# Rotary partner rows by DMA, and the second attention's preparation moved into the feed-forward before it

### What is the reference?

```python
def L0_attn(h):                      # H, NOPE, ROPE, VD = 16, 128, 64, 128
    q = (rmsnorm(h @ q_a_w.T, q_a_ln_w) @ q_b_w.T)       # latent 192
    q_nope, q_pe = split(q.reshape(B, S, H, 192))
    ckv, k_pe = split(h @ kv_a_w.T)                      # latent 64, rotary 64
    kv = rmsnorm(ckv, kv_a_ln_w) @ kv_b_w.T
    q_pe = q_pe * cos + rotate_half(q_pe) * sin          # rotate_half: [-x2, x1]
    k_pe = k_pe * cos + rotate_half(k_pe) * sin
    probs = softmax(where(causal, (q . k) * 192**-0.5, -inf))
    return (probs @ v) @ o_w.T

def L1_attn(x):                      # 16 heads of 16
    q, k, v = x @ Wq, x @ Wk, x @ Wv
    scores = (q @ k.T) * tril        # masked scores are 0, not -inf
    return (softmax(scores / 16.0) @ v) @ Wo

def L1_ffn(x):                       # ternary weights, groups of 64
    g, u = split(x @ ternary(w_gate_up).T)
    return rms_norm(silu(g) * u) @ ternary(w_proj).T

x = x + L0_attn(ln(x)) + L0_moe(ln(x))   # 8 experts, top 2, and a shared one
x = x + L1_attn(ln(x)) + L1_ffn(ln(x))
```

### What does the change do?

In the first attention the partner rows are no longer computed by TensorE: their weights leave the packed array, and VectorE multiplies the rotary rows of each query product by the (negated) sine into a tile `st`, from which two DMAs of 32 rows each write them, in swapped order, to `bt`. Pieces 4 and 7 of each pair become empty, and the lead of the pieces over the units grows from 6 to 7 steps. The load of the next pair's weights and of an expert's is issued between these copies.

In the last feed-forward, SyncE now loads the output weights and the triangle, ScalarE and VectorE split the weights, ScalarE runs one exponential at the end, and GpSimd centres the first sequence and zeroes the two value buffers in 16 memsets of 512 columns; the buffers lie in memory that the feed-forward has done with. The value windows are packed closer (4 x 128 columns and not 4 x 160), for which heads are stored in reversed order within a group.

```diff
@@ latent_attention
-        wqh = [L.within(f"wqh{i}", [P, 2, 3 * P], F32R, spare + 6 * P * i) for i in range(2)]
+        wqh = [L.within(f"wqh{i}", [P, 2, 2 * P], F32R, spare + 4 * P * i) for i in range(2)]
...
+        st = [L.within(f"st{i}", [P, CH], F32, spare + 16 * P + CH * (2 + i)) for i in range(2)]
...
-        LEAD = 6
+        LEAD = 7
+
+        PIECE = {2: (0, 0), 3: (0, 1), 5: (1, 0), 6: (1, 1)}
+        swapped = [sem("swapped0"), sem("swapped1")]
@@ sync
-                    wait(sp, w_lo, 2 * p)
-                    wait(sp, pe_lo, p)
-                    if p:
-                        sp.dma_start(pk[:], L.dram["pairs"][p]).then_inc(pk_landed, 16)
-
-                    if p < E - SPARE:
-                        load_w1(p)
+                    for a in range(4 * p, 4 * p + 4):
+                        b, r0 = a // 2, rope_rows(a % 2).start
+                        sp.wait_ge(scaled, a + 1)
+                        wait(sp, q_added, a - 3)
+                        for to, of in ((r0, r0 + ROPE // 2), (r0 + ROPE // 2, r0)):
+                            sp.dma_start(bt[b % 2][to:to + ROPE // 2, :], st[b % 2][of:of + ROPE // 2, :]).then_inc(
+                                swapped[a % 2], 16)
+                        if a % 4 == 1 and p + 1 < PAIRS:
+                            sp.wait_ge(w_lo, 2 * (p + 1))
+                            sp.wait_ge(pe_lo, p + 1)
+                            sp.dma_start(pk[:], L.dram["pairs"][p + 1]).then_inc(pk_landed, 16)
+                        if a % 4 == 3 and p < E - SPARE:
+                            load_w1(p)
@@ tensor
+                    if i > 1 and i not in PIECE:
+                        return
@@ vector, aux_scale
-                    if j == 2:
-                        b = 2 * p + c
-                        wait(dve, q_added, 2 * b - 2)
-                        nc.vector.tensor_mul(bt[b % 2][:].rearrange("p (b s) -> p b s", b=2), src, tab).then_inc(scaled, 1)
-                    else:
-                        a = 4 * p + 2 * c + j
-                        wait(dve, q_lo, a - 1)
-                        nc.vector.tensor_mul(qt[a % 2][:].rearrange("p (b s) -> p b s", b=2), src, tab).then_inc(scaled, 1)
+                    wait(dve, swapped[j], 16 * 2 * (b - 1))
+                    nc.vector.tensor_mul(st[b % 2][rows, :].rearrange("p (b s) -> p b s", b=2), src[rows], sin[rows])
+                    wait(dve, q_lo, a - 1)
+                    nc.vector.tensor_mul(qt[a % 2][:].rearrange("p (b s) -> p b s", b=2), src, tab).then_inc(scaled, 1)
@@ scalar
-                    if 0 <= step + LEAD - 2 < NAUX:
-                        queries_hi(step + LEAD - 2)
+                    if 0 <= step + LEAD - 3 < NAUX:
+                        queries_hi(step + LEAD - 3)
@@ gpsimd
-                        pool.wait_ge(scaled, 6 * p + 3 * c + 2 + j)
+                        pool.wait_ge(swapped[j], 16 * 2 * (b + 1))
                         nc.gpsimd.tensor_add(qt[a % 2][rows, :], qt[a % 2][rows, :], bt[b % 2][rows, :]).then_inc(q_added, 1)
@@ ternary_ffn, sync
+                sp.wait_ge(u_done, NPC)
+                sp.dma_start(L.wo[:], L.dram["wo_st"].rearrange("(k p) n -> p k n", p=P)).then_inc(L.wo_landed, 16)
+                sp.dma_start(L.tril[:], L.dram["tril"]).then_inc(L.wo_landed, 16)
@@ ternary_ffn, scalar
+                act.wait_ge(L.wo_landed, 32)
+                nc.scalar.copy(L.woh[:], L.wo[:]).then_inc(wo_hi, 1)
+
+                nc.scalar.activation(warm[:], eps[:], ACT.Exp)
@@ ternary_ffn, vector
-                dve.wait_ge(vbar_done, 1)
-                nc.vector.tensor_copy(L.vbar[:], vb_ps[:])
+                    if t == 3:
+                        dve.wait_ge(vbar_done, 1)
+                        nc.vector.tensor_copy(L.vbar[:], vb_ps[:])
+                        dve.wait_ge(wo_hi, 1)
+                        nc.vector.tensor_sub(L.wol[:], L.wo[:], L.woh[:])
@@ ternary_ffn, gpsimd
+                pool.wait_ge(xbar_ready, 1)
+                pool.wait_ge(u_done, NPC)
+                nc.gpsimd.tensor_sub(L.xcf[:], L.XTh[:, :, 0:S],
+                                     L.xbar[:, :, 0:1].broadcast_to([P, KD, S])).then_inc(centring, 1)
...
+                pool.wait_ge(accd, NPC)
+                pool.wait_ge(h_lo, NPC)
+                for k in range(2):
+                    for g in range(H1 // 4):
+                        nc.gpsimd.memset(L.vz[0][:, k, g].bitcast(F32), 0.0)
+                pool.wait_ge(down_done, NT // NC)
+                for k in range(2):
+                    for g in range(H1 // 4):
+                        nc.gpsimd.memset(L.vz[1][:, k, g].bitcast(F32), 0.0)
@@ second_attention: the same loads, splits, centring and memsets leave
-                for i in range(4):
-                    centre(0, i)
-                for i in range(2):
-                    nc.gpsimd.memset(vz[i][:].bitcast(F32), 0.0).then_inc(vz_zero, 1)
...
-                dve.wait_ge(w_landed, 32)
```

More of the change, by code:

```diff
@@ L69, in constants @@
     c[64:, C_COSO:C_COSO + S] = 1.0
-    c[:64, C_SINQ:C_SINQ + S] = sins.T
-    c[64:, C_SINQ:C_SINQ + S] = sins.T
+    c[:64, C_SINQ:C_SINQ + S] = -sins.T
+    c[64:, C_SINQ:C_SINQ + S] = -sins.T
     f = np.zeros((P, F_END), np.float32)
@@ L495, in latent_attention @@
         spare = (E - SPARE) * KD * 2 * INTER
-        wqh = [L.within(f"wqh{i}", [P, 2, 3 * P], F32R, spare + 6 * P * i) for i in range(2)]
-        wql = [L.within(f"wql{i}", [P, 2, 3 * P], F32R, spare + 6 * P * (2 + i)) for i in range(2)]
-        qt = [L.within(f"qt{i}", [P, CH], F32, spare + 24 * P + CH * i) for i in range(2)]
+        wqh = [L.within(f"wqh{i}", [P, 2, 2 * P], F32R, spare + 4 * P * i) for i in range(2)]
+        wql = [L.within(f"wql{i}", [P, 2, 2 * P], F32R, spare + 4 * P * (2 + i)) for i in range(2)]
+        qt = [L.within(f"qt{i}", [P, CH], F32, spare + 16 * P + CH * i) for i in range(2)]
+        st = [L.within(f"st{i}", [P, CH], F32, spare + 16 * P + CH * (2 + i)) for i in range(2)]
         wvh = [L.sb(f"wvh{i}", [P, 2, D], F32R, ctx=ctx) for i in range(3)]
@@ L571, in aux @@
                     p, i = n // AUX, n % AUX
+                    if i > 1 and i not in PIECE:
+                        return
                     out = x_ps[n % 2]
-                    if n >= 2 and i in (2, 3):
+                    if i in (2, 3):
                         pe.wait_ge(w_lo, 2 * p + i - 1)
-                    elif n >= 2:
-                        pe.wait_ge(scaled, 6 * ((n - 2) // AUX) + (n - 2) % AUX - 1)
+                    else:
+                        wait(pe, scaled, 4 * p + {0: 0, 1: -1, 5: 2, 6: 1}[i])
                     w = pk
@@ L701, in aux_scale @@
                     p, i = n // AUX, n % AUX
-                    if i < 2:
+                    if i not in PIECE:
                         return
-                    c, j = piece(i)
-                    dve.wait_ge(aux_done, n + 1)
+                    c, j = PIECE[i]
+                    dve.wait_ge(aux_done, 6 * p + {2: 3, 3: 4, 5: 5, 6: 6}[i])
+                    a, b, rows = 4 * p + 2 * c + j, 2 * p + c, rope_rows(j)
                     src = x_ps[n % 2][:].rearrange("p (b s) -> p b s", b=2)
-                    tab = CN[:, (C_COSE, C_COSO, C_SINQ)[j]:][:, 0:S].unsqueeze(1).broadcast_to([P, 2, S])
-                    if j == 2:
-                        b = 2 * p + c
-                        wait(dve, q_added, 2 * b - 2)
-                        nc.vector.tensor_mul(bt[b % 2][:].rearrange("p (b s) -> p b s", b=2), src, tab).then_inc(scaled, 1)
-                    else:
-                        a = 4 * p + 2 * c + j
-                        wait(dve, q_lo, a - 1)
-                        nc.vector.tensor_mul(qt[a % 2][:].rearrange("p (b s) -> p b s", b=2), src, tab).then_inc(scaled, 1)
+                    tab, sin = (CN[:, at:at + S].unsqueeze(1).broadcast_to([P, 2, S])
+                                for at in ((C_COSE, C_COSO)[j], C_SINQ))
+                    wait(dve, swapped[j], 16 * 2 * (b - 1))
+                    nc.vector.tensor_mul(st[b % 2][rows, :].rearrange("p (b s) -> p b s", b=2), src[rows], sin[rows])
+                    wait(dve, q_lo, a - 1)
+                    nc.vector.tensor_mul(qt[a % 2][:].rearrange("p (b s) -> p b s", b=2), src, tab).then_inc(scaled, 1)
                 def aux_fold_lo(n):
@@ L784, in rotary_hi @@
                     act.wait_ge(pk_landed, 16 * (p + 1))
[L785 to L789, removed]
+                    wait(act, scaled, 4 * (p - 1))
+                    src = pk[:, K_PE:K_NOPE].rearrange("p (k c) -> p k c", k=2)
+                    nc.scalar.copy(wqh[p % 2][:, :, CKV:3 * CKV], src).then_inc(pe_hi, 1)
                 def fold_hi(n):
@@ L806, in queries_hi @@
                     p, i = n // AUX, n % AUX
-                    if i >= 2 and piece(i)[1] != 2:
-                        c, j = piece(i)
+                    if i in PIECE:
+                        c, j = PIECE[i]
                         a = 4 * p + 2 * c + j
```

(71 more changed lines are left out.)

58 lines of the change are left out of this document (27 added, 31 removed).

### Where does the old version spend its time?

How to read it: one execution, slowest core, us unless ns; L and a number is a source line. 1 busy time by engine, 2 the same in 40 slices (tenths; PEclk the granted TensorE clock), 3 DMA queues, 4 the chain that set the end, 5 groups by cost and what they waited for, 6 DMA issues and landing times. The chain is left out here.

```text
span 725.4 us, 13259 instructions
## 1 busy us (share of the span) xinstructions
PE 606.6 (84%) x3846; PEld 539.5 (74%) x3846; DVE 496.4 (68%) x1533; ACT 451.7 (62%) x1247; POOL 368.0 (51%) x297
## 2 busy tenths in 40 slices
PE   3679899999899997699897979688579892899996
PEld 3657789889789896488786767676558792888886
DVE  5767867767677675595564549667646526899995
ACT  3626679779697786685453537133338702799895
POOL 0324346355554560165676566435276708665753
PEclk9668999999999999799999999899899996699999
DMA  8162130330201012445757731001069911033000
GB/s 300 56 259 83 57 129 10 120 125 4 76 16 56 16 32 108 160 146 168 277 155 258 233 116 44 23 16 37 1 240 118 123 14 43 1 45 59 17 16 16
DMA packets 42806, 68.42 MB, mean 94 GB/s; under 512 B 3312, under 2 KB 33904, under 8 KB 42224
## 3 DMA queue, kind: packets, MB, share of 16 engines
q1 hardware_dynamic: 41200, 63.38, 30.1%
q0 software_dynamic: 1536, 4.20, 1.8%
HBM read 52.09 MB, written 15.47 MB: 93 GB/s over the span
## 5 line engine op out<-in xcount | busy, mean ns | idle before, releaser
L1280 POOL TENSOR_TENSOR rw2l<-raw,rw2h 128x1024 fp32r<-128x1024 f32 x23 | 57.9, 2517 | 74.3 <-ACT rw2h L1199 74.2
L866 POOL TENSOR_TENSOR qt<-qt,bt 64x512 f32<-64x512 f32 x32 | 41.1, 1286 | 67.3 <-DVE qt L715 66.2
L1844 POOL TENSOR_TENSOR pn<-ex,rs 128x384 f32<-128x384 f32 x64 | 52.9, 827 | 38.3 <-DVE rs L1770 38.2
L869 POOL TENSOR_TENSOR ql<-qt,qh 128x512 fp32r<-128x512 f32 x32 | 41.2, 1286 | 39.0 <-ACT qh L812 39.0
L697 DVE TENSOR_TENSOR ptl<-t_ps,pth 128x384 fp32r<-128x384 f32 x64 | 35.7, 558 | 21.1 <-ACT pth L775 18.6
L775 ACT CAST pth<-t_ps 128x384 fp32r<-128x384 f32 x64 | 30.2, 472 | 29.7 <-PE t_ps L621 29.5
L182 PE MATMUL o_ps<-wvh,cxh 128*128 128x256 f32 x128 | 38.4, 300 | 11.0 <-DVE cxl L692 11.0
L1199 ACT CAST rw2h<-raw 128x1024 fp32r<-128x1024 f32 x23 | 24.1, 1049 | 33.8 <-PE rd_ps L184 28.9
L1645 PE MATMUL s_ps<-kz,qs 128*128 128x128 f32 (+1 forms) x128 | 30.4, 323 | 14.9 <-DVE mx L1759 13.7
L1718 ACT ACTIVATE ex<-sm,nm 128x256 f32<-128x256 f32 x64 | 32.9, 514 | 14.3 <-DVE nm L1765 13.9
L1654 PE MATMUL t_ps<-ident,pn 128*128 128x128 f32 x192 | 34.7, 292 | 8.4 <-DVE ptl L1775 7.5
(11 more groups left out here) (323 smaller groups left out, 2564.9 us busy)
## 6 DMA issues: line engine op xcount, KB each, us to landing
raw<-in_w SPq DMA_DIRECT2D x23, 512.0 KB, 3.7
raw<-in_w SPq DMA_DIRECT2D x8, 1024.0 KB, 8.4
pk<-in_pairs SPq DMA_DIRECT2D x8, 960.0 KB, 5.1
qs<-heads SPq DMA_DIRECT2D x6, 512.0 KB, 18.8
kz<-heads SPq DMA_DIRECT2D x24, 128.0 KB, 12.2
expert_rows<-zero SPq DMA_DIRECT2D x1, 2944.0 KB, 15.4
xg<-expert_rows SPq DMA_DIRECT2D x23, 128.0 KB, 3.3
expert_results<-y SPq DMA_DIRECT2D x23, 128.0 KB, 3.4
```

What stands on the lines that cost most here:

```text
L866: nc.gpsimd.tensor_add(qt[a % 2][rows, :], qt[a % 2][rows, :], bt[b % 2][rows, :]).then_inc(q_added, 1)
L869: nc.gpsimd.tensor_sub(ql[p % 2][:, j, c * CH:(c + 1) * CH], qt[a % 2][:], qh[p % 2][:, j, c * CH:(c + 1) * CH]).then_inc(q_lo, 1)
L1280: nc.gpsimd.tensor_sub(w2l[i % 3][:], raw2[i % 3][:], w2h[i % 2][:]).then_inc(w2_lo, 1)
L1844: nc.gpsimd.tensor_mul(pn[u % 3][:].rearrange("p (i c) -> p i c", c=P), ex[u % 4][:, 0:LIVE].rearrange("p (i c) -> p i c", c=P), rs[u % 4] ...
```

### How fast was the old version?

| | before |
|---|---|
| time, median of three | 729.62 us |
| the profiled execution's own time, its span | 727.16 us, 725.4 us |
| TensorE busy | 606.6 us (84%) |
| VectorE, ScalarE, GpSimd busy | 496.4, 451.7, 368.0 us |
| TensorE's mean granted clock | 0.933 of full speed |
| DMA, mean over the span | 94 GB/s |

### What was expected?

TensorE was taken to pace the first attention, ScalarE close behind, and late preparation to delay the second. 729.6 - 10 (first) - 12 (second) = 707.6 us, about 2 less for the clock: 706, range 697 to 716.

### Did it help?

The edit saved 2.8% of the run time.

The kernel after took 710.36 us (706.21 to 720.89, five executions) against 728.02 for the kernel before beside it. The ratio is 0.9716, with a 95% interval of 0.9678 to 0.9755: 20.7 us less, by 17.8 to 23.4. On another chip the same pair gave 0.9788 (0.973 to 0.9845), 15.5 us less: faster there too, though not clearly by 2%.

What follows compares the result with a forecast made beforehand.

Steps and rivals of the forecast that it cites:

- 12 us from the second attention: Second attention: starting its first exponential earlier and dropping the low half of the output weights, less memset delays, gains 12 us net.
- 10 from the first: First attention: dropping 16 of 48 query products from TensorE gains 12 us, 10 after the loss at the start.
- 2 from the clock: Before the second attention: TensorE no longer falls idle where the granted clock was 0.59 then 0.81, worth about 2 us.
- 11.6 us were forecast for it: Head of the second attention: with its preparation ready, the first exponential can begin near 600.4, not 612.02, gaining 11.6 us.
- 1 to 2 us were set aside for them: Feed-forward: the memsets, cut in sixteen, run beside VectorE's down projection sums and may hold up TensorE 1 to 2 us.
- the 1.46 us of the output weights: Second attention: the low half of the output weights, 1.46 us on the chain, goes too.
- 12 of TensorE's 18.5 us as gained: First attention: sixteen products of 1.16 us take 18.5 us off TensorE; with ScalarE close behind, 12 us count as gained.
- I expect this hidden except at the start: First attention: several units of lead hide the partner rows' DMA, except the first copy queuing behind two spilled tensors, losing 2 us.
- ScalarE's share of busy time: First attention: ScalarE is busy about 24 of 30 us, four behind TensorE's 28.3, so only part of TensorE's saving counts.

### Why was the prediction right, and where the first attention's part of it was not?

The forecast was 706 us, with 697 to 716 around it; 710.36 came out on the first chip, 715.52 on the second. It was made of 12 us from the second attention, 10 from the first and 2 from the clock. The second attention's part was right; the first attention's was too large, and that 715.52 still lay in the range is owed to the range's width.

**The main cause is the head of the second attention.** With the preparation alone moved into the feed-forward, and the first attention left as it was, the kernel took 714.45 us, where the whole change took 715.52 us and the kernel before 730.84 us on the same chip; on another it took 716.9 us beside 732.95. The second attention took 112.3 to 112.7 us in every kernel that had all of the preparation moved, and 126.4 to 126.6 in every one without it. Of these 13.8 us, 11.6 lie ahead of the first exponential, which begins 1.5 us into the block and not 13.1. This step was right in size as well: 11.6 us were forecast for it, and 11.6 measured.

**What those 11.6 us were.** Before, one thing came after another: the triangle's load, 4.33 us of VectorE's waiting, then a negation of two columns that took 7.87 us beside GpSimd's memsets. With the two memsets alone put back at the head of the block, the second attention took 117.2 us, 4.6 more than 112.6. So the memsets alone are a third of the gain and not the two thirds of those 11.6 us that the row of 7.87 us suggests: started at once, they end 7.0 us into the block, and one negation gets in between them. In the kernel before they stood behind 4.3 us of centring, and were longer too (8.67 us for 2 x 5120 columns, 6.98 for 2 x 4096, as the value windows are packed closer now), and so ended 13.1 us into the block. The load, the centring, the weights and the exponential's table were not put back one by one, so how the other 9 us divide among them is not shown. The page "SBUF — State Buffer" of the Trainium skill, section "Who interferes with whom", says that VectorE and GpSimd share a pair of ports, that an instruction such as a `tensor_scalar` in a two-port mode and a GpSimd instruction exclude each other for their whole length, and that one of VectorE's with at most one input in SBUF, outside those modes, does not contend. The trace agrees: the negation, a tensor_scalar from SBUF to SBUF, took 2.16 and 3.40 us until a memset ended, and 0.17 us without; a mask with its scores in PSUM and the triangle in SBUF took 0.42 us in the middle of one.

**The memsets in the feed-forward.** 1 to 2 us were set aside for them on VectorE's sums. A sum takes 0.48 us with them and without, and at the same granted clock (0.94) the stage took 56.6 and 56.7 us with them, 56.7 and 56.8 without. Those sums, with one input in PSUM and one in SBUF, are not of the kind that is shut out.

**The clock.** 2 us were forecast from TensorE's no longer falling idle. In the first 20 us of the block the granted clock was 0.83 and had been 0.62, and from the first exponential to the end 0.97 and had been 0.92. From the first exponential to the end the block took 111.1 us, and 113.4 before, so this and the 1.46 us of the output weights are 2.3 us together, where 3.5 were forecast.

**The first attention: the step that failed.** The forecast took 12 of TensorE's 18.5 us as gained, and said of the partner rows' DMA, "I expect this hidden except at the start". With the sines multiplied by VectorE and the rows copied, the stage took 242.7 to 243.4 us in four traces; with TensorE's partner products, 250.3, 249.5 and 247.5: 6 us less on average, not 10. Two terms of the forecast were off. From the first unit to the last (the casts of their transposed probabilities) the stage fell by 9.4 us (214.2 for 223.6), not by 12. And the first unit came 3.9 us later into the stage (22.2 us for 18.3), not 2.

The first of the two: with four fifths of those partner products left out and nothing put in their place, 14.8 us of TensorE's work, the units took 8.8 us less. They don't fall by all, because a unit without a query product still takes 2.86 us, and that time is set by ScalarE and VectorE in turn. The timeline after, one such unit from its cast to the next:

```profile
264.52 0.46 ACT L786 CAST pth<-t_ps 128x384 fp32r<-128x384 f32 x1
...
265.00 0.56 DVE L710 TENSOR_TENSOR ptl<-t_ps,pth 128x384 fp32r<-128x384 f32 x1 [0.20 <-ACT pth L786]
...
265.48 0.42 DVE L705 TENSOR_TENSOR cxl<-c_ps,cxh 128x256 fp32r<-128x256 f32 x1
265.81 0.28 DVE L683 CUSTOM_DVE_ANT_0 sm<-s_ps,consts 128x128 f32<-128x128 f32 x1
...
266.02 0.42 DVE L686 CUSTOM_DVE_ANT_0 sm<-s_ps,consts 128x256 f32<-128x256 f32 x1
...
266.48 0.40 ACT L770 ACTIVATE sm<-sm,least 128x128 f32<-128x128 f32 x1 [0.51 <-DVE least L686]
...
266.88 0.49 ACT L772 ACTIVATE sm<-sm,least 128x256 f32<-128x256 f32 x1
...
267.38 0.45 ACT L786 CAST pth<-t_ps 128x384 fp32r<-128x384 f32 x1
```

Each line begins as the one before it lets it: the high halves on ScalarE, the two low halves and the next unit's mask on VectorE, its exponentials on ScalarE, and again. ScalarE is idle for 0.51 us of it and VectorE for 0.7 to 1.3, so neither looks full in the windows, and the forecast put ScalarE's share of busy time where this order belonged.

The second is the copies and the start. With the 64 copies left out and all else as in the change, the stage took 238.1 us and not 242.7. So they cost 4.6 us, 1.4 of them at the start and the rest at 0.6 us a pair, where the forecast had them hidden behind the lead. The rows themselves were hidden: without the copies ScalarE waits as long for GpSimd's sum (0.96 us a pair, 0.97 with them). What the copies hold up is the load of the next pair's packed weights, issued behind them in SyncE's queue, where two copies take 1.14 us to issue: ScalarE waited 1.3 us a pair for that load, and not at all without the copies. With the load issued one copy earlier and all copies kept, the units from first to last took 2.7 us less (211.2 for 213.9; 210.6 without copies), but the first unit came 1.6 us later, as then copies stood behind the load. The other 2.5 us of the later start aren't explained by the copies; the lead of 7 steps for 6 and the new order of the pieces were not tried by themselves.

**What the forecast didn't have: the stages behind may give these 6 us back.** In two comparisons they hardly reached the end. With only the first attention changed the kernel was 2.2 us faster, a ratio of 0.997, whose interval contains 1; and on one chip the whole change was not faster than the preparation alone. In others they did, in whole or in part: the whole change's 20.7 us on the first chip are 7 more than the second attention's 13.8; with the packed weights' load one copy earlier it was 18.0 us less (712.1 for 730.08), 4 more than those; with the copies left out the kernel took 703.74 us for 730.08, 26.3 less, where the two stages together explain about 25; and with four fifths of the partner products left out it was 12.7 us less, where the first attention, alone touched, has 8 to 11. These gains are known to 3 to 7 us either way. So whether a single kernel keeps the 6 us isn't settled by these runs. What moves behind is unchanged code. With only the first attention changed the experts took 5.9 us more than before, half of it in the shared expert, which follows the granted clock, and half in the routed ones (over all profiles the experts took 223.6 to 227.9 us without that change and 226.8 to 232.3 with it). In the routed experts ScalarE waited 10.2 to 15.8 us for loads of expert weights in the six profiles with it and 4.1 to 7.9 us in the four without; whether these waits are on the path isn't shown. For the whole change beside the preparation alone the feed-forward took 5.9 us more. In the feed-forward it is the granted clock: 0.97 over the stage in one and 0.86 in the other. Here are the same three matmuls, behind the same wait of 1.1 us for a sum, first of the preparation alone, then of the whole change:

```profile
587.13 0.38 PE L1907 MATMUL df_ps<-wp,hh 128*128 128x256 f32 x1 [1.11 <-DVE XR L1984]
587.35 0.28 PE L1909 MATMUL df_ps<-wp,hl 128*128 128x256 f32 x1
587.47 0.28 PE L1907 MATMUL df_ps<-wp,hh 128*128 128x256 f32 x1
```

```profile
582.91 0.58 PE L1920 MATMUL df_ps<-wp,hh 128*128 128x256 f32 x1 [1.12 <-DVE XR L1997]
583.29 0.42 PE L1922 MATMUL df_ps<-wp,hl 128*128 128x256 f32 x1
583.51 0.41 PE L1920 MATMUL df_ps<-wp,hh 128*128 128x256 f32 x1
```

From the second on they follow each other at 0.12 us in one and at 0.22 in the other. "TensorE: Matmul & The Clock Gate", in the Trainium skill, section "HAM oscillation — how this bites in real kernels", says that pauses of TensorE between its matmuls bring the lower clock back and that what follows then starts at it. The traces agree that the clock falls behind a pause, but not always at once: both kernels had waited 3.11 us for the last low half of the products a few microseconds before, and both issued a few matmuls behind that wait 0.12 us apart before they fell to 0.21 us, the half clock. Why only one of them fell again is open. That the shorter first attention is the reason, and not chance in when each pause falls, is open too: both profiles of the whole change had it (60.8 and 60.9 us); the kernel with the memsets back and the one with the load issued earlier, which have it too, did not (56.7 both).

### What carries over to other kernels?

Where a block begins with loads, zeroes and tables that wait for nothing in the block ahead, and that block has idle engines and memory it has done with, the move is worth the whole of the head: 11.6 us to the first exponential here, at no cost, at the same granted clock, to the block that took it in. Before you count on work taken off the busiest engine, look for a unit in the trace that lacks that work, here the last seven units of the stage before the change at 2.9 us: it shows what is left to gain. A copy whose rows come in time can still hold back the next load in its queue, so look at that load's wait too. And compare the same stage of unchanged code across profiles before a few microseconds are put down to a change, for here the feed-forward took 55.0 to 60.9 us with the same instructions, at a granted clock of 0.97 to 0.86.

### What did the runs show of the hardware?

- One stage, the shared expert, is the same code in all ten profiles and took 89.6 and 89.8 us at a mean granted clock of 0.94, 92.1 to 92.5 at 0.93, 93.6 to 93.8 at 0.91, and 94.5 and 94.6 at 0.89. The clock orders all ten.
- A negation of two columns took 0.17 us alone and 7.87 us beside two memsets of GpSimd; a `tensor_tensor` of 1024 columns from SBUF to SBUF took 1.21 us beside GpSimd's memsets of 512 columns and 1.22 without them, and 1.46 beside GpSimd's `tensor_tensor` and cast.
- A copy of 32 rows of 2 KB between partitions took 2.0 us from issue to landing (the median of 64), and the eight copies of a pair cost the stage 0.6 us, through the load behind them: two copies take 1.14 us to issue.
- The first memset stopped the negation in both kernels, but only with the memsets put back did one negation get in between the two (601.38); in the kernel before it waited through both. What decides this wasn't tried.
